# GNN attention layer: projected edge features placed ahead by ScalarE, gathers that accumulate onto them

## The diff under test

The accumulating gather takes over the addition. TensorE projects a window of group s+2 while it works on group s, ScalarE copies it from `ps_a` into `rows`, and the indirect DMA gathers with `compute_op=ALU.add`, so the table's row is added onto what stands in `rows`. VectorE's `add_rows` is gone. The edge features are loaded ahead of the indices, and the gather waits for each window's copy in place of the group's release. Group 0 is projected and placed ahead of the output pre-projection, group 1 after it.

```diff
--- before.py
+++ after.py
@@ -183,7 +183,7 @@
         pe_group = sem("pe_group")
         dve_group = sem("dve_group")
         projected = sem("projected")
-        added = sem("added")
+        placed = sem("placed")
         packed = sem("packed")
         e_turned = sem("e_turned")
         scaled = sem("scaled")
@@ -294,10 +294,11 @@
 
             def load(it, r, windows, after, after2):
                 s = it * RING + r
+                sp.wait_ge(projected, (s + 1) * Q)
+                sp.dma_start(ee_sb[:, r, :], ee[bass.ds(s, 1)].rearrange("a p c -> (a p) c")).then_inc(ee_ready[r], 16)
                 sp.wait_ge(pe_group, s + 1)
                 sp.wait_ge(dve_group, s + 1)
                 sp.dma_start(ints_sb[:, r, :], ints[bass.ds(s, 1)].rearrange("a p c -> (a p) c")).then_inc(ints_ready[r], 16)
-                sp.dma_start(ee_sb[:, r, :], ee[bass.ds(s, 1)].rearrange("a p c -> (a p) c")).then_inc(ee_ready[r], 16)
 
             def store_table(g, k):
                 sp.wait_ge(tb_done, g + 1)
@@ -361,16 +362,15 @@
             def gather(it, r, windows, after, after2):
                 s = it * RING + r
                 pool.wait_ge(ints_ready[r], it * 16 + 16)
-                pool.wait_ge(pe_group, s + 1)
-                if r > 0:
-                    pool.wait_ge(o_out, 16)
-                pool.sem_inc(passed_pool, 1)
                 for q in range(windows):
+                    pool.wait_ge(placed, s * Q + q + 1)
+                    pool.sem_inc(passed_pool, 1)
                     for j in range(q * QT, q * QT + QT):
                         pool.indirect_dma_start(
                             out=rows[:, r, j, :], out_offset=None, in_=table,
                             in_offset=bass.IndirectOffsetOnAxis(
                                 ap=ints_sb[:, r, SRC_COLS.start + j:SRC_COLS.start + j + 1], axis=0),
+                            compute_op=ALU.add,
                         ).then_inc(gathered[r][q], 16)
 
             pool.wait_ge(table_out, 16 * NG)
@@ -433,6 +433,16 @@
             node_groups(act, node_part, lag=2)
             act.wait_ge(tb_psum, NG)
 
+            def place(s, r, q):
+
+                act.wait_ge(projected, (s + RING) * Q + q + 1)
+                nc.scalar.copy(rows[:, r, q * QT:(q + 1) * QT, :].rearrange("p (a b) c -> p a (b c)", a=2),
+                               ps_a[:, q % 2, :, 0:2 * ROW]).then_inc(placed, 1)
+
+            act.wait_ge(table_out, 16 * NG)
+            for q in range(Q):
+                place(0, 0, q)
+
             def bring_back(g, k):
                 act.wait_ge(ht_kept, NG)
                 if not (isinstance(g, int) and g < 2):
@@ -443,21 +453,41 @@
             act.wait_ge(o_pre, NG)
             act.dma_start(o_dram, o_sb).then_inc(o_out, 16)
 
-            def exps(s, r, windows):
-
-                act.wait_ge(added, s * Q + windows)
+            act.wait_ge(o_out, 16)
+            for q in range(Q):
+                place(1, 1, q)
+
+            def logits(s, it, r, windows):
+
+                for q in range(windows):
+                    act.wait_ge(gathered[r][q], it * 16 * QT + 16 * QT)
                 nc.scalar.copy(logit[:, :, :], rows[:, r, :, D:ROW].rearrange("p j h -> p h j")).then_inc(packed, 1)
+
+            def exps(s, r):
+
                 act.wait_ge(decay_in, s + 1)
                 act.wait_ge(rescaled, s + 1)
                 nc.scalar.activation(decay[:, :], decay_log[:, :], ACT.Exp).then_inc(decay_done, 1)
                 act.wait_ge(centred_done, s + 1)
                 nc.scalar.activation(ex[:, r, :, :], centred[:, :, :], ACT.Exp).then_inc(ex_done, 1)
 
-            exps(0, 0, Q)
+            logits(0, 0, 0, Q)
+            exps(0, 0)
 
             def group(it, r, windows, after, after2):
+                s = it * RING + r
+                r1, it1 = (r + 1) % RING, it + (r + 1) // RING
+                r2 = (r + 2) % RING
+                for q in range(min(Q - 3, after2)):
+                    place(s + 2, r2, q)
                 if after:
-                    exps(it * RING + r + 1, (r + 1) % RING, after)
+                    logits(s + 1, it1, r1, after)
+                for q in range(Q - 3, min(Q - 2, after2)):
+                    place(s + 2, r2, q)
+                if after:
+                    exps(s + 1, r1)
+                for q in range(Q - 2, after2):
+                    place(s + 2, r2, q)
 
             rounds(act, group)
 
@@ -483,6 +513,7 @@
         @block.tensor
         def _(pe):
             pe.sem_inc(pe_group, RING)
+            pe.sem_inc(projected, RING * Q)
             pe.sem_inc(pair_done, 2)
 
             def weights():
@@ -520,8 +551,6 @@
                     last = nc.tensor.matmul(ps_c[:, k, j * P:(j + 1) * P], ht_ring[:, k, j * P:(j + 1) * P],
                                             w_out_t[:, :], start=True, stop=True)
                 last.then_inc(o_pre_psum, 1)
-            node_groups(pe, pre_output)
-            pe.wait_ge(o_pre, NG)
             pe.wait_ge(tb_done, NG)
 
             def project(n, q, r, it):
@@ -529,7 +558,7 @@
                 if q == 0:
                     pe.wait_ge(ee_ready[r], it * 16 + 16)
                 if not (isinstance(n, int) and n < 2):
-                    pe.wait_ge(added, n - 1)
+                    pe.wait_ge(placed, n - 1)
 
                 for j in (0, 2, 1, 3):
                     half = j // 2
@@ -541,6 +570,10 @@
 
             for q in range(Q):
                 project(q, q, 0, 0)
+            node_groups(pe, pre_output)
+            pe.wait_ge(o_pre, NG)
+            for q in range(Q):
+                project(Q + q, q, 1, 0)
 
             passes = pe.alloc_register("pe_passes")
             pe.reg_mov(passes, 0)
@@ -560,12 +593,8 @@
             turn_logits(0)
             spread_bounds(0)
             turn_maxima(0)
-            project(Q, 0, 1, 0)
-            project(Q + 1, 1, 1, 0)
-
             def group(it, r, windows, after, after2):
                 s = it * RING + r
-                r1, it1 = (r + 1) % RING, it + (r + 1) // RING
                 r2, it2 = (r + 2) % RING, it + (r + 2) // RING
                 pe.wait_ge(span_done, s + 1)
                 for q in range(windows):
@@ -578,18 +607,18 @@
                     window(r, q, q % 4, (q // 2) % 2)
                     if q % 2 or q == windows - 1:
                         window_den(q - q % 2, 1 + q % 2, (q // 2) % 2).then_inc(pair_done, 1)
-                    if q + 2 < after:
-                        project((s + 1) * Q + q + 2, q + 2, r1, it1)
+                    if 2 <= q < after2 + 2:
+                        project((s + 2) * Q + q - 2, q - 2, r2, it2)
 
                 if after:
                     spread_bounds(s + 1)
-                if after2:
-                    project((s + 2) * Q, 0, r2, it2)
+                if Q - 2 < after2:
+                    project((s + 2) * Q + Q - 2, Q - 2, r2, it2)
                 width = pe.value_load(span[0:1, r:r + 1], min_val=0, max_val=NPAD)
                 if after:
                     turn_maxima(s + 1)
-                if after2:
-                    project((s + 2) * Q + 1, 1, r2, it2)
+                if Q - 1 < after2:
+                    project((s + 2) * Q + Q - 1, Q - 1, r2, it2)
 
                 with pe.If(width >= WIN):
                     with pe.Fori(WIN, width + 1, WIN):
@@ -731,16 +760,6 @@
             dve.wait_ge(acc_zero, 1)
             dve.wait_ge(set_step, 2)
 
-            def add_rows(n, q, r, it):
-
-                dve.wait_ge(projected, n + 1)
-                dve.wait_ge(gathered[r][q], it * 16 * QT + 16 * QT)
-                g = rows[:, r, q * QT:(q + 1) * QT, :].rearrange("p (a b) c -> p a (b c)", a=2)
-                v.tensor_tensor(g, g, ps_a[:, q % 2, :, 0:2 * ROW], ALU.add).then_inc(added, 1)
-
-            for q in range(Q):
-                add_rows(q, q, 0, 0)
-
             passes = dve.alloc_register("dve_passes")
             dve.reg_mov(passes, 0)
             at = dve.alloc_register("extra_node")
@@ -844,7 +863,7 @@
                 v.tensor_tensor(centred[:, :, :], logit[:, :, :], max_back.rearrange("p (h j) -> p h j", h=H),
                                 ALU.subtract).then_inc(centred_done, 1)
 
-            def spread_ex(s, r, q, after, r1, it1):
+            def spread_ex(s, r, q):
 
                 if q % 2 == 0:
                     dve.wait_ge(pair_done, s * (Q // 2) + q // 2 + 1)
@@ -852,16 +871,12 @@
                 dve.wait_ge(sx_done, s * Q + q + 1)
                 sum_sx(q % 4, sum_done)
 
-                for w in {Q - 2: (Q - 2, Q - 1), Q - 1: ()}.get(q, (q,)):
-                    if w < after:
-                        add_rows((s + 1) * Q + w, w, r1, it1)
-
-            def start_group(s, it, r, after):
+            def start_group(s, r):
 
                 dve.wait_ge(ex_done, s + 1)
                 dve.wait_ge(hot_done, s + 1)
                 for q in range(2):
```

(8 more changed lines are left out.)

## The program it belongs to

```python
h = jnp.maximum(_layernorm(x, axis=-1), 0.0)
# _L0_gnn_ref(h, edge_attr_64, src, dst, ...), then x + its result:
x = jnp.concatenate([nfeats[src], efeats], axis=1)
x_proj = (x @ W_proj_w.T + W_proj_b).reshape(-1, H, D)
e = jnp.sum(x_proj * attn_vec, axis=-1)
emax = jax.ops.segment_max(e, dst, num_segments=N)
ex = jnp.exp(e - emax[dst])
denom = jax.ops.segment_sum(ex, dst, num_segments=N)
alpha = ex / denom[dst]
m = (x_proj * alpha[:, :, None]).reshape(-1, H * D)
h_neigh = jax.ops.segment_sum(m, dst, num_segments=N)
h = jax.nn.relu((h_neigh + nfeats) @ W_out_w.T + W_out_b)
mu = jnp.mean(h, axis=-1, keepdims=True)
var = jnp.mean((h - mu) ** 2, axis=-1, keepdims=True)
return (h - mu) * jax.lax.rsqrt(var + 1e-05) * ln_gamma + ln_beta
```

## The kernel as it stood

| | before |
|---|---|
| time, median of 3 runs | 2229.26 us (2227.74 to 2233.42) |
| span of the profiled execution | 2225.2 us |
| GpSimd busy | 1613.9 us (73%) |
| TensorE matmul busy | 1540.4 us (69%) |
| TensorE weight load busy | 1283.0 us (58%) |
| VectorE busy | 1399.4 us (63%) |
| ScalarE busy | 118.8 us (5%) |
| HBM traffic over the span | 83 GB/s |

### Profiler output for the unedited kernel

One profiled execution on the slowest core, in us unless ns is written; L12 is line 12 of the kernel. 1 busy time (PEld: TensorE's weight loads), 2 busy tenths in 40 slices (PEclk: granted clock), 3 DMA queues, 4 the chain that ended last, 5 costly groups with the idle time before them and its releaser, 6 DMA issues.

```text
span 2225.2 us, 29643 instructions
## 1 busy us (share of the span) xinstructions
PE 1540.4 (69%) x7457; PEld 1283.0 (58%) x7457; DVE 1399.4 (63%) x4613; ACT 118.8 (5%) x321; POOL 1613.9 (73%) x1670
## 2 busy tenths in 40 slices
PE   4357767767677676677776776767777767677663
PEld 3346655656566565556665655656555656566553
DVE  5546666666566566666666666656656666566566
ACT  5100000000000000000000000000000000000005
POOL 1777777777777777777777777777777777777725
PEclk9655555555555555555555555555555555555557
DMA  4423323223233232232332323323323223233222
GB/s 119 155 54 79 94 76 96 76 75 97 75 82 91 76 96 74 76 96 76 79 93 75 97 74 77 96 75 88 84 76 96 75 75 97 75 85 87 76 67 58
DMA packets 83343, 187.36 MB, mean 84 GB/s; under 512 B 28470, under 2 KB 49288, under 8 KB 76392
## 3 DMA queue, kind: packets, MB, share of 16 engines
q0 software_dynamic: 51584, 109.05, 21.3%
q1 hardware_dynamic: 29384, 70.75, 9.2%
q10 hardware_dynamic: 2208, 6.10, 0.8%
HBM read 175.95 MB, written 9.72 MB: 83 GB/s over the span
## 4 chain that ended last, share of the span: by engine, by line
POOL 69%; issue 24%; DVE 2%; PE 2%; ACT 1%; ACTq 1%; DVEq 0%; DMA 0%; POOLq 0%; SPq 0%
POOL rows L370 69%; ACT h_ring L430 1%; DVE stats L682 0%; PE ps_c L608 0%; DVE sx L754 0%; ACTq L412 0%; PE ps_a L631 0%; DVE acc L769 0%; DVE sx_sum L760 0%; PE ps_d L510 0%; DVE mv L685 0%; POOL acc L396 0%; PE ps_b L510 0%; DVE acc L942 0%; PE ps_a L502 0%
## 5 line engine op out<-in xcount | busy, mean ns | idle before, releaser
L370 POOL DMA_INDIRECT rows<-table,ints_sb x1612 | 1566.2, 972 | 496.8 <-issue 496.8
L608 PE MATMUL ps_c<-sx,rows 128*128 128x80 f32 x3224 | 802.2, 431 | 264.3 <-DVE sx_sum L760 264.3
L608 PEld LDWEIGHTS ps_c<-sx,rows 128*128 128x128 f32 x3224 | 717.3, 328 | 374.4 <-DVE sx_sum L760 295.9
L739 DVE TENSOR_TENSOR rows<-rows,ps_a 128x528 f32<-128x528 f32 x403 | 282.6, 701 | 407.1 <-DMA rows<-table,ints_sb 403.7
L537 PE MATMUL ps_a<-w_edge,ee_sb 64*128 64x132 f32 x3224 | 502.8, 464 | 37.3 <-DVE rows L739 36.3
L537 PEld LDWEIGHTS ps_a<-w_edge,ee_sb 64*128 64x128 f32 x3224 | 380.1, 321 | 126.1 <-issue 52.5
L769 DVE TENSOR_TENSOR acc<-acc,ps_c 32x40 f32 x1612 | 310.2, 192 | 127.1 <-DVE acc L769 71.5
L760 DVE TENSOR_REDUCE sx_sum<-sx 128x80 f32<-128x320 f32 x403 | 279.0, 692 | 13.9
L754 DVE TENSOR_TENSOR sx<-one_hot,ex 128x320 f32<-128x320 bf16 x403 | 198.1, 491 | 98.3 <-issue 62.7
L550 PE MATMUL ps_b<-ident,logit 128*128 128x128 f32 x51 | 24.2, 475 | 237.8 <-ACT logit L449 237.8
L614 PE MATMUL ps_c<-sx_sum,ones 128*128 128x160 f32 x404 | 165.7, 514 | 0.0
(11 more groups left out here) (96 smaller groups left out, 633.1 us busy)
## 6 DMA issues: line engine op xcount, KB each, us to landing
ee_sb<-ee_in SPq DMA_DIRECT2D x51, 1024.0 KB, 5.4
rows<-table,ints_sb POOLq DMA_INDIRECT x1612, 2.5
ints_sb<-ints_in SPq DMA_DIRECT2D x51, 128.5 KB, 2.1
table<-rows SPq DMA_DIRECT2D x12, 264.0 KB, 2.7
o_dram<-rows ACTq DMA_DIRECT2D x1, 3136.0 KB, 9.6
rows<-o_dram SPq DMA_DIRECT2D x1, 3136.0 KB, 11.5
out<-x_sb SPq DMA_DIRECT2D x12, 256.0 KB
x_sb<-x_in SPq DMA_DIRECT2D x1, 512.0 KB, 4.8
```

Source lines behind the costliest of these rows:

```text
L370: pool.indirect_dma_start(out=rows[:, r, j, :], out_offset=None, in_=table, in_offset=bass.IndirectOffsetOnAxis(ap=ints_sb[:, r, SRC_COLS. ...
L608: nc.tensor.matmul(ps_c[:, bank, first:first + H * WIN], rows[:, r, q * QT + j, 0:D], sx[:, k, j, :, :].rearrange("p h n -> p (h n)"), sta ...
L739: v.tensor_tensor(g, g, ps_a[:, q % 2, :, 0:2 * ROW], ALU.add).then_inc(added, 1)
```

## Forecast, written ahead of the run

The prediction took GpSimd's gathers, run one after another, to bound the kernel. From 2229 us if nothing grew, 0.2 us more for each of 1612 gathers, 322 us, gave 2551 us, range 2222 to 2990 us.

## On the chip

Run time went up by 43.9%.

| | before | after |
|---|---|---|
| time, median | 2230.4 us (4 runs, 2227.74 to 2233.42) | 3210.32 us (4 runs, 3209.81 to 3210.70) |
| ratio after / before | | 1.4387, 95% interval 1.4364 to 1.441 |
| span of the profiled execution | 2225.2 us | 3208.3 us |
| GpSimd busy | 1613.9 us | 2600.3 us |
| VectorE busy | 1399.4 us | 1134.9 us |

The changed kernel is slower by 980 us. The page of the profile after shows the chain, the gathers, ScalarE's copies that took the place of VectorE's addition, and the gathers' DMA queue. They answer to the earlier trace rows.

The account below looks back on a forecast made before the run.

Parts of the forecast that it names:

- GpSimd's gathers bound the kernel: Where the change acts: GpSimd bounds it, with 1612 gathers one after another from 62.3 to 2118.5 us, median 0.944 us.
- taking the addition from VectorE saves next to nothing: VectorE's 403 additions, 282.6 us, are hidden behind GpSimd; only those after the last gather count, at most eight, 5.6 us.
- ScalarE's copies fit: ScalarE, busy for 119 us, gains copies of the same size as VectorE's removed additions, and these fit.
- a later start and a shorter end cancel: Some 5 us lost before the first gather, at most 5.6 us saved after the last; the two cancel.
- The price of the add: On each of 1612 gathers: estimated 0.2 us, 322 us in all; if work grew as the operands, 0.472 us, 761 us.
- the DMA engines would not bound it: The DMA queue has room, with the gathers at 21.3% of the engines; even twice that would not bound the kernel.
- The sign: Whole kernel: slower by over 0.3%, chance 0.72; within 0.3%, 0.19; faster by over 0.3%, 0.09.

## Review

### Why the prediction was right in its sign and wrong in its size

The main cause of the outcome: GpSimd prepares the gathers one after another and bounds the kernel, and a gather with `compute_op=add` keeps it busy for 1.545 us in place of 0.944 us (medians; the means are 1.583 and 0.972). 1612 x 0.611 us = 985 us, against a measured 980 us, from 2230.4 to 3210.32 us. Two runs show it from both sides. With the add taken out of the changed kernel and all else kept, it took 2226.44 us, 0.9988 of the kernel before (0.9979 to 0.9998). With the add alone put into the kernel before, it took 3185.24 us.

- **That GpSimd's gathers bound the kernel: right.** The chain that ended last was 69% GpSimd and 24% issue before, and is 76% and 16% after. The prediction gave all of this chain to the gathers; of the 24% issue, 534 us, 496.8 us lay ahead of them. Nothing that other engines gained came through.
- **That taking the addition from VectorE saves next to nothing: right.** VectorE's busy time fell from 1399.4 to 1134.9 us, but before the change it had stood idle for 403.7 us ahead of those very additions, waiting for gathers. With plain gathers in the changed order, and so without VectorE's additions, the kernel gained 2.4 of 2228.81 us, ratio 0.9988.
- **That ScalarE's copies fit: right.** They are 403 of 596 ns, 240.1 us, and GpSimd waited 13.0 us for them in all, 11.7 us of it ahead of the first gather.
- **That a later start and a shorter end cancel: nearly right, with small misses in the terms.** About 5 us were forecast on each side. The first gather starts 8.0 us later, since it now waits for edge features, projection and copy. From the last gather to the end 10.7 us were gained; with plain gathers in the same order the gain was 2.1 us, so the rest comes with the slower gathers. VectorE's busy time after the last gather was 67.7 us before, 65.2 us with plain gathers and 59.4 us in the changed kernel, so it had less left to do. With plain gathers 7.0 us were lost at the start, and what made up for them was mostly the stretch of the gathers, 4.7 us shorter, for which the prediction had no term.
- **The price of the add: this is the step that failed.** The prediction took 0.2 us for each gather, with 0.472 us, half of 0.944 us, as its upper bound, because a row with the add has three operands to handle where a plain one has two. Measured were 0.60 us in the median, 0.61 us in the mean. The model behind the bound was wrong: it let the whole gather scale with the operands of its rows, and no row of the trace said that a gather's time goes by its rows at all. With 64 rows in place of 128, a plain gather still took 0.903 us, so on a straight line through the two 0.86 of its 0.944 us is there before any row. With the add, 128, 64 and 32 rows took 1.545, 1.412 and 1.342 us: even 32 rows with it take 0.40 us more than 128 without. On these lines the add raises the part per instruction by about 0.42 us, and the cost of a row from 0.64 to 2.1 ns, which is some three times and not one and a half. With the part by the row alone, 0.18 us for each gather, the sum would be 2229 + 290 = 2519 us; with the part per instruction alone, 2229 + 677 = 2906 us. Only both together pass the upper end of the range, 2990 us, and the larger one had no term of its own in the sum.
- **That the DMA engines would not bound it: right.** The gathers' queue took 31.6% of them, after 21.3%. With the gathered bytes halved, the gather stayed at a median of 1545 ns and the kernel took 3205.05 us.

The sign was right, but no measured row stood behind it: that the gather would grow at all was a judgement, held at 0.72.

What GpSimd does in the extra 0.42 us per instruction stays open: the trace shows one busy instruction and nothing inside it. Shown is that the 0.60 us come with the add alone, do not go by bytes, and go by rows only for the smaller part.

### What to carry to other kernels

Where one engine issues small DMAs back to back and bounds the kernel, the number of instructions times the time of one is the budget, and an option on the DMA that frees another engine is paid there. Price the option by itself with a one-line edit (here 0.60 us on each of 1612 gathers) and ask whether the freed engine was waiting for the issuing one anyway. An upper bound for such a price must not be made by scaling the known time with the data, unless a run with fewer rows has shown that the time follows the rows.

### What the runs showed of the hardware

- **An indirect gather is mostly a fixed cost on GpSimd.** Plain, 128 rows of 528 bytes took 0.944 us and 64 rows 0.903 us. The Trainium skill, page "DMA: Bandwidth & Descriptors", section "Anatomy of one DMA — SWDGE (gpsimd) path", calls the generation of descriptors small and says that many can be emitted before the added cost shows. The 41 ns that 64 more rows cost agree with the latter. Where it calls the generation small, the measurement decides: each plain gather kept GpSimd busy for 0.944 us, and these gathers bound the kernel before the change.
- **With the add each row travels as a packet of its own.** The queue's packets in the trace of the changed kernel are 206336 of 528 bytes, one for each of 1612 x 128 rows, and 25792 of 4 bytes, 16 for each gather. Before the change they were 25792 of 4224 bytes, which is eight rows, and again 25792 of 4 bytes. The time from issue to landing went from 2.5 to 3.3 us. The Trainium skill, page "DMA: Bandwidth & Descriptors", section "SWDGE vs HWDGE vs iDMA", says that a packet is preferably up to 4096 bytes and holds up to 64 descriptors. The plain gathers' packets of 4224 bytes lie just above that size, and those of the accumulating gathers, one row of 528 bytes each, far below it. The packets explain the smaller part of the price at most: with 32 rows they fell from 144 to 48 for each gather, and it still took 1.342 us of 1.545. The DMA engines had room, with the gathers' queue at 31.6% of them.
- **The bytes on record do not show the second read.** The queue moved 109.05 MB with the add and without, though the add has to read what stands in `rows`. Its time rose all the same, from 0.213 x 2225.2 = 474 us to 0.316 x 3208.3 = 1014 us for each engine.
- **One gather of 20.2 to 21.8 us lies in every run, beside VectorE's clearing of `acc` and its addition onto `x_sb`.** In the changed kernel's timeline (start us, us, engine, line) it is this one:

```profile
89.01 21.81 POOL L369 DMA_INDIRECT rows<-table,ints_sb  x1 [0.30 <-issue]
```

And of VectorE, in the same view:

```profile
91.71 11.15 DVE L757 MEMSET acc<- 128x13312 f32 x1 [2.72 <-issue]
102.78 6.63 DVE L758 TENSOR_TENSOR x_sb<-x_sb,be_row 128x6272 f32<-128x6272 f32 x1
```

Before the change it is 21.08 us at 72.47, with VectorE's clearing at 75.04. In all eight runs this gather ends a fixed time after VectorE's addition does, 0.8 us with plain gathers and 1.3 to 1.4 us with the add, which is 0.1 us less than a gather takes at its median there. So it looks as if it were held until both had ended. ScalarE's store to `o_dram` starts beside it as well (at 89.0 us in the changed kernel) but has landed by 98.1 us, 12.7 us before the gather ends. No run left one of them out, so the cause is not shown. The long gather is nearly the same on both sides and no part of the difference.
